# Eight-core decoder block: the chain of small steps behind attention, rewritten

## The chip, the cores and the metric

The kernel runs on the 8 cores of one Trainium2 chip, one program on all of them. Each core takes its own batch element as its own; for the router of the first expert layer it also works through the other seven. The metric is the device time in microseconds of the slowest core. Five engines work side by side on a core: PE (TensorE, matrix products), DVE (VectorE), ACT (ScalarE), POOL (GpSimd) and SP (SyncE, which here issues all transfers). They meet at semaphores.

## The reference

`x` is 8 x 256 tokens x 128 features. Six sublayers follow one another, each on a layer norm of `x` and added to it:

```python
x = x + minGRU(ln(x))             # log-space scan, 256 wide
x = x + cross_attention(ln(x), ctx, dist)   # 16 heads of 8, bias -log(dist)
x = x + moe(ln(x))                # 8 experts, top 2, capacity over all tokens, silu, + its input
x = x + gated_linear_attention(ln(x))       # state S = g*S + k v^T, phi = elu + 1
x = x + mlstm(ln(x), ctx, ctx)    # 4 heads of 32
x = x + moe2(ln(x))               # 8 experts, top 2, exact gelu, biases
```

The mLSTM sublayer, which the change touches most:

```python
igate = [q,k,v] @ ig_kernel + ig_bias;  fgate = [q,k,v] @ fg_kernel + fg_bias
log_fg = log_sigmoid(fgate);  cums = cumsum(log_fg)
log_D = cums[s] - cums[t] + ig[t]  (t <= s);  D = exp(log_D - max_log_D)
C = (q k^T / sqrt(32)) * D
normalizer = max(|sum(C)|, exp(-max_log_D))
h = (C / (normalizer + 1e-6)) @ v
hn = (h - mean(h)) * rsqrt(var(h) + 1e-6) * outnorm_weight    # per head
```

## The kernel before

Everything of a core's element fits in SBUF. 256 tokens are two tiles of 128 partitions. The work is written by hand as one ordered stream per engine. Up to about 261 us the streams of eight elements are interleaved by due times (`yield rnn_at(...)`, `proj_at(...)`, `unit_at(...)`): minGRU, projections, attention units and the router. In this part PE, ACT and DVE are all nearly full. `later_setup` (L1496 on DVE) is one of the pieces laid into it, near 155 us; it prepares weights of later layers.

Behind it, `combine`, `middle`, `tail` and `second_moe` run one after the other for the core's own element only, so each step waits for the one before:

- `combine`: experts' outputs are weighed and summed.
- `middle`, linear attention: `layer_norm` and `normalised` on DVE with POOL's power in between (`inverse_root`, L530), transpose on PE (`turn`, L815), copy on ACT (`turn_out`, L635), four products, `phi`, then for four pairs of state rows: PE spreads keys (`spread_k`, L1085) and queries (`spread_q`, L1093) over partitions, ACT copies (L760), POOL multiplies by the values (L604), DVE scans (L1570) and multiplies by the queries (L1576), PE folds (`fold`, L1101). `decay_l` is the scan's factor, half of tanh plus a half.
- `middle`, mLSTM: gates' product (L1129, L1130), then on DVE and ACT log-sigmoid of the forget gate (`fsum`, `fabs`, `fmin`, L1589 to L1592; `Exp` L765, `Ln` L767), a running sum, a running maximum (L1595 to L1599), PE spreads the negated maximum over 128 partitions with products of 4 rows (`row`, L1150), ACT takes exponentials (L775, L776), POOL cuts the triangle (L614), DVE multiplies with `q k^T` (L1610), PE makes the weighed values (`weigh_m`, L1155 to L1157; 12 products of 33 columns, the last column is the sum of the weights).
- `tail`: the norm per head on DVE (L1628 to L1656), with one power on POOL (L620).
- `second_moe`: eight experts, PE without a gap.

Float32 products are two instructions each, so ten products are x20 in a row of the profile. `keep_clock(n)` (L810) issues n products of zeros (128x128 by 128x256) whose result nobody reads. They stand in PE's queue like any other instruction, in the places where PE would idle in this part: 9 ahead of `turn(3)`, 6 ahead of `turn(4)`, 10 ahead of the row products, 5 and 9 in `tail`.

ScalarE evaluates functions from a table set that has to be loaded. Before the change these loads (ACT_TABLE_LOAD) are placed automatically, right ahead of the first function that needs another set.

Of the kernel before, what the change touches and what calls it, by code (L numbers as in the profile page):

```python
# [21 lines left out]
P = 128  # L22
# [86 lines left out]
def decoder(nc, a, out):  # L109
    with ExitStack() as ctx:  # L110
# [3 lines left out]
        def sig(name, per):  # L114
            return Signal(nc, ctx, name, per)
# [28 lines left out]
        warm = sb("warm", [P, 1])  # L144
# [132 lines left out]
        later_done = ctx.enter_context(nc.semaphore("later_done"))  # L277
        counting_set = ctx.enter_context(nc.semaphore("counting_set"))
# [74 lines left out]
        lin_vg = sig("lin_vg", 2)  # L353
# [274 lines left out]
        def _(act):  # L628

            act.wait_ge(consts_set, CONSTS)  # L630
            nc.scalar.activation(warm[:], tiny[:], ACT.Tanh)
# [5 lines left out]
            def rnn(k):  # L637
# [14 lines left out]
                if k == 0:  # L652

                    yield rnn_at(k, 0.62)
                    act.wait_ge(dist_loaded.sem, 16 * SLOTS)
                    for j in range(SLOTS):
                        nc.scalar.activation(nb[:, j], nb[:, j], ACT.Ln, bias=tiny[:, 0:1]).then_inc(log_dist.sem, 1)
                    nc.scalar.activation(warm[:], tiny[:], ACT.Tanh)
# [84 lines left out]
            def middle():  # L743
# [10 lines left out]
                nc.scalar.activation(gT, bank[6][:, 0:S], ACT.Tanh, bias=bg_half[:, 0:1], scale=0.5).then_inc(lin_vg.sem, 1)  # L754
                for i in range(1, HD // 2):
# [4 lines left out]
                    nc.scalar.copy(kb_copy[:, i % 2], bank[KEY_BANKS[i]][:].rearrange("p (r t) -> p r t", r=2)).then_inc(kb_copied.sem, 1)  # L760
                yield 0.46
                turn_out(4, bank[7], k)
                yield 0.505
                act.wait_ge(fabs_ready.sem, fabs_ready.at(k, 1))
# [16 lines left out]
            def second_moe():  # L781
                turn_out(5, bank[7], 0)
                act.wait_ge(route_in[1].sem, 1)
                nc.scalar.activation(ex[:], ex[:], ACT.Exp).then_inc(route_exp[1].sem, 1)
                for e in range(NE):
# [13 lines left out]
        def _(pe):  # L799
# [269 lines left out]
            def middle():  # L1069
# [3 lines left out]
                keep_clock(9)  # L1073
# [39 lines left out]
                spread_k(2)  # L1113
                spread_q(1)
                fold(0)
                spread_k(3)
# [9 lines left out]
                pe.wait_ge(ctx_loaded.sem, ctx_loaded.at(k, ctx_loaded.per))  # L1126
                pe.wait_ge(y_ready.sem, NE)
# [15 lines left out]
                for h in range(MH):  # L1143
# [6 lines left out]
                    nc.tensor.matmul(bank[5 + h // 2][:, half(h % 2)], row[:, h], mrow, start=True, stop=True).then_inc(mb_psum.sem, 1)  # L1150
# [58 lines left out]
        def _(dve):  # L1209
# [286 lines left out]
            def later_setup():  # L1496
# [3 lines left out]
                nc.vector.tensor_scalar(bg_half[:], bg_l[:], 0.5, None, ALU.mult).then_inc(later_done, 1)  # L1500
                nc.vector.tensor_copy(counting[:], earlier_and_ones[:]).then_inc(counting_set, 1)
# [37 lines left out]
            def middle():  # L1539
# [21 lines left out]
                dve.wait_ge(lin_vg.sem, lin_vg.at(k, 2))  # L1561
                link(nc.vector.tensor_scalar(decay_l, gT, 0.5, 0.5, ALU.mult, ALU.add))
# [26 lines left out]
                link(nc.vector.tensor_scalar(fsum, bank[3][32:32 + MH, 0:S], gbias[32:32 + MH, 0:1], None, ALU.add))  # L1589
                nc.vector.scalar_tensor_tensor(fabs, fsum, -1.0, fsum, ALU.mult, ALU.max).then_inc(fabs_ready.sem, 1)  # L1590
                nc.vector.tensor_scalar(fmin, fsum, 0.0, None, ALU.min)
                link(nc.vector.tensor_scalar(ig, bank[3][0:MH, 0:S], gbias[0:MH, 0:1], None, ALU.add))  # L1592
# [4 lines left out]
                link(nc.vector.tensor_tensor_scan(umax, u36[0:MH, :], u36[0:MH, :], -BIG, ALU.max, ALU.max))  # L1597
                nc.vector.tensor_scalar(mrow, umax, -1.0, None, ALU.mult).then_inc(m_ready.sem, 1)
# [14 lines left out]
            def tail():  # L1613
# [14 lines left out]
                mean = mark(nc.vector.tensor_reduce(mstat[:, 0], hb[:, :, 0:MD], AX_X, ALU.add))  # L1628
                weight = mark(nc.vector.tensor_copy(nrm_g, hb[:, :, MD]))
                after(mean)  # L1630
# [52 lines left out]
def _layout(inp):  # L1683
# [37 lines left out]
    for h in range(MH):  # L1721
        row[h, h] = 1
# [59 lines left out]
```

## Time and profile before

| what | value |
|---|---|
| median of 3 runs | 352.73 us (352.0 to 352.75) |
| the profiled execution, device time | 351.78 us |
| its span on the slowest core (core 3) | 350.0 us |
| spans of cores 0 to 7 | 349.3, 348.3, 347.8, 350.0, 348.3, 349.3, 349.7, 349.7 us |
| busy share, core 3: PE, DVE, ACT, POOL | 90%, 68%, 69%, 20% |
| chain that ended last: PE, DVE, ACT | 63%, 13%, 9% |

All rows come from this one execution. Times in them are microseconds from the start of the core's span; where a row is not of core 3, the group says so. An instruction group is written as line, engine, operation, output<-inputs, shape, count; in brackets stands how long its engine idled before it and what ended that. PE's ends are modelled, since its products overlap: what counts is the distance from start to start.

### The profile page before, as it was taken

The numbers are of one execution on the slowest core, as the hardware profiler recorded it, in microseconds if no ns is written. First come the engines' busy times: TensorE is split into PE (matmuls) and PEld (weight loads), VectorE is DVE, ScalarE is ACT, GpSimd is POOL, SyncE is SP. The second block draws the span as 40 slices with busy tenths as digits, with TensorE's granted clock in tenths as the row PEclk, the third lists the DMA queues.
The fourth block names the chain that finished last, engine by engine and source line by source line (L and its number), as shares of the span: only waits on it lengthen the run. The fifth ranks groups of instructions, "written<-read, shape, count | busy, mean of one in ns | idle before, by whom it ended". The sixth has DMA issues, their size and how long they took to land.

```text
span 350.0 us, 8391 instructions; the slowest of 8 cores (347.8 to 350.0 us)
## 1 busy us (share of the span) xinstructions
PE 316.4 (90%) x2823; PEld 255.3 (73%) x2823; DVE 238.1 (68%) x974; ACT 241.8 (69%) x559; POOL 69.6 (20%) x94
## 2 busy tenths in 40 slices
PE   5955498999999999999999999999988998898996
PEld 3643375787677877877877877788857786687996
DVE  4165568969989979988978987677638584454212
ACT  1583059999999899999989989987972214305451
POOL 4141232232350241213214113000000130120000
PEclk9698769999999999999999999999999999769999
DMA  6803705926717505705303404934040000000000
GB/s 168 286 1 90 164 3 147 276 79 158 191 51 159 142 12 131 188 21 129 70 1 104 96 1 114 239 90 120 0 122 3 0 0 2 0 0 2 2 2 15
DMA packets 26115, 29.57 MB, mean 84 GB/s; under 512 B 2764, under 2 KB 21460, under 8 KB 24792
## 3 DMA queue, kind: packets, MB, share of 16 engines
q1 hardware_dynamic: 26072, 29.03, 32.8%
q8 instruction: 23, 0.38, 0.5%
q14 instruction: 20, 0.16, 0.2%
HBM read 24.70 MB, written 4.33 MB: 83 GB/s over the span
## 4 chain that ended last, share of the span: by engine, by line
PE 63%; DVE 13%; ACT 9%; issue 7%; DMA 4%; POOL 1%; SPq 1%; DVEq 0%; ACTq 0%; POOLq 0%
PE bank L916 12%; PE bank L1001 8%; PE bank L938 8%; PE bank L836 6%; PE bank L897 5%; PE bank L810 5%; ACT prob L693 4%; PE bank L1185 4%; PE bank L1020 3%; DMA kr<-bounce_k 2%; PE bank L845 2%; PE bank L815 2%; DVE mix L1393 2%; DVE mix L1289 2%; DVE mix L1295 1%
## 5 line engine op out<-in xcount | busy, mean ns | idle before, releaser
L693 ACT ACTIVATE prob<-mix,mneg 128x256 f32<-128x256 f32 x256 | 120.4, 512 | 7.0 <-DVE mneg L1393 6.9
L1393 DVE CUSTOM_DVE_ANT_0 mix<-bank,nb 128x256 f32<-128x256 f32 x256 | 97.2, 418 | 20.4 <-PE bank L897 14.7
L916 PE MATMUL bank<-rnn_pack,prob 128*128 128x128 f32 x512 | 80.7, 280 | 0.1
L680 ACT COPY pT<-bank 128x512 f32<-128x512 f32 x112 | 65.2, 582 | 4.9 <-PE bank L916 4.4
L916 PEld LDWEIGHTS bank<-rnn_pack,prob 128*128 128x128 f32 x512 | 57.0, 141 | 14.7 <-issue 12.0
L897 PE MATMUL bank<-kr,qr 72*128 72x256 bf16 x256 | 49.6, 276 | 2.2 <-DMA kr<-bounce_k 2.0
L938 PE MATMUL bank<-pT,v_pad 128*32 128x128 f32 x1024 | 41.2, 278 | 3.1 <-ACT pT L680 3.0
L938 PEld LDWEIGHTS bank<-pT,v_pad 128*32 128x32 f32 x1024 | 24.3, 109 | 18.7 <-issue 10.6
L810 PE MATMUL bank<-idle_zeros 128*128 128x256 f32 x122 | 32.7, 424 | 2.2 <-POOL phalf L517 1.3
L836 PE MATMUL bank<-n_rnn_xnT,rnn_pack 128*128 128x256 f32 x96 | 31.5, 439 | 2.2 <-ACT mix L649 1.2
L897 PEld LDWEIGHTS bank<-kr,qr 72*128 72x128 bf16 x256 | 25.0, 100 | 8.9 <-DMA kr<-bounce_k 2.2
L1001 PE MATMUL bank<-w_down,hid 128*128 128x128 f32 x256 | 31.1, 275 | 0.0
L1001 PEld LDWEIGHTS bank<-w_down,hid 128*128 128x128 f32 x256 | 30.2, 192 | 0.4
L810 PEld LDWEIGHTS bank<-idle_zeros 128*128 128x128 f32 x122 | 25.8, 217 | 6.5 <-POOL phalf L517 1.3
L649 ACT ACTIVATE mix<-bank,b_rnn_half 128x256 f32<-128x256 f32 x48 | 21.0, 478 | 8.5 <-PE bank L836 8.1
L836 PEld LDWEIGHTS bank<-n_rnn_xnT,rnn_pack 128*128 128x128 f32 x96 | 18.3, 221 | 5.9 <-ACT mix L649 2.6
L792 ACT ACTIVATE hid<-bank,later_pack 128x256 f32<-128x256 f32 x32 | 13.1, 476 | 11.8 <-PE bank L1185 11.7
L1393 DVE DVE_READ_ACCUMULATOR2_ANT mneg<- 128x1 f32 x256 | 21.1, 83 | 0.0
L1675 DVE SCALAR_TENSOR_TENSOR x_e<-bank,gate,x_e 128x128 f32<-128x128 f32 x16 | 5.0, 347 | 20.1 <-PE bank L1001 20.1
L635 ACT COPY n_rnn_xnT<-bank 128x256 f32<-128x256 f32 x10 | 3.8, 380 | 20.1 <-PE bank L815 20.0
L563 POOL TENSOR_TENSOR mix<-mix,qk_p 128x512 f32<-128x512 f32 x7 | 8.1, 1161 | 47.5 <-DVE qk_p L1341 47.5
L845 PE MATMUL bank<-rnn_pack,mix 128*128 128x128 f32 x64 | 9.9, 303 | 8.1 <-DVE mix L1300 8.1
(254 smaller groups left out, 460.2 us busy)
## 6 DMA issues: line engine op xcount, KB each, us to landing
qr<-bounce_q SPq DMA_DIRECT2D x24, 192.0 KB
kr<-bounce_k SPq DMA_DIRECT2D x24, 192.0 KB
w_up<-in_w_up SPq DMA_DIRECT2D x8, 512.0 KB, 8.3
w_down<-in_w_down SPq DMA_DIRECT2D x8, 512.0 KB, 10.0
nb<-in_dist SPq DMA_DIRECT2D x8, 256.0 KB, 6.9
bounce_q<-qk_p SPq DMA_DIRECT2D x8, 192.0 KB, 2.4
bounce_k<-qk_p SPq DMA_DIRECT2D x8, 192.0 KB, 2.5
later_pack<-in_later_pack SPq DMA_DIRECT2D x1, 1028.5 KB
```

The lines of the kernel that those rows point to most:

```text
L649: last = nc.scalar.activation(dst[:, e], gate_bank(k, g)[:, e * S:(e + 1) * S], ACT.Tanh, bias=b_rnn_half[:, g * EH + e:g * EH + e + 1], s ...
L680: nc.scalar.copy(pT[:, unit % PT_RING], bank[TURN + unit % 2][:]).then_inc(pT_act.sem, 1)
L693: last = nc.scalar.activation(prob[:, unit % PROB_RING, j], sc[:, unit % SC_RING, j], ACT.Exp, scale=-1.0, bias=mneg[:, k % 2, col:col + 1])
L810: nc.tensor.matmul(bank[idle][:, 0:S], idle_zeros[:, 0:P], idle_zeros[:], start=True, stop=True)
L836: last = nc.tensor.matmul(gate_bank(k, g)[:, half(e)], w_rnn[:, c * P:(c + 1) * P], n_rnn.xnT[:], start=True, stop=True)
L845: last = nc.tensor.matmul(bank[RNN][:, tok(n)], hT[:, e, tok(n)], wd_rnn[:, e], start=(e == 0), stop=(e == EH - 1))
L897: last = nc.tensor.matmul(bank[SCORE + unit % 2][:, half(j)], qr[:, k % 2, h, tok(qt)], kr[:, k % 2, h, :], start=True, stop=True)
L916: last = nc.tensor.transpose(bank[TURN + unit % 2][:, tok(NT * j + kt)], prob[:, unit % PROB_RING, j, tok(kt)], ident[:])
L938: last = nc.tensor.matmul(bank[VALUE][g * GROUP:(g + 1) * GROUP, to:to + P], window, pT[:, unit % PT_RING, tok(NT * j + kt)], start=first, ...
L1001: last = nc.tensor.matmul(to[:, tok(n)], hid[:, e % HID_RING, c, tok(n)], w_down[:, e, c], start=(c == 0), stop=(c == FC - 1))
L1185: last = nc.tensor.matmul(bank[2 * (e % 2) + c2][:, half(c)], w_up[:, e, f:f + P], n_moe.xnT[:], start=True, stop=True)
L1393: last = nc.vector.tensor_tensor_reduce(sc[:, unit % SC_RING, j], bank[SCORE + unit % 2][:, j * S:(j + 1) * S], nb[:, k, qt], 1.0, BIG, AL ...
```

## The change

- **Tables.** Every table load of ScalarE is written by hand (`preload_act_table_set`): the set with tanh and exp at the start and after the logarithms of the distances, the set with both ln and exp behind the last key copy of the linear layer, gelu behind the router's `Exp`. Before, ln was loaded between `Exp` and `Ln` of the gates, and the exp set again after it. The first wait for constants and the warming `Tanh` calls are gone.
- **Linear layer.** `decay_l` is made by ACT instead of DVE. Key 3 is spread ahead of query 1 and of fold 0. `keep_clock(9)` becomes `keep_clock(7)`.
- **Gates.** ACT takes `Abs` with its bias straight from PSUM; `fsum` is gone and `fmin` is one instruction. The matrix `row` holds -1, so the negation `mrow` is gone and `umax` goes straight into the product.
- **Filler.** Three products of zeros, into bank 3, behind the last row product and ahead of the weighed values.
- **Values.** The context used as values is centred per head in `later_setup`, with one reduction and two updates on DVE; PE waits for that ahead of the gates.
- **Norm per head.** As the values have no mean, the mean and its subtraction go, and a copy from PSUM takes the place of the latter. Instead of dividing by the normalizer and then by the deviation, one power of (mean square + 1e-6 x normalizer squared) does both.

The diff, cut to its core:

```diff
@@ -627,8 +627,8 @@
-            act.wait_ge(consts_set, CONSTS)
-            nc.scalar.activation(warm[:], tiny[:], ACT.Tanh)
+            TANH_EXP, LN_EXP, GELU = "exp_and_others", "natural_log_exp_and_others", "gelu_and_others"
+            act.preload_act_table_set(TANH_EXP)
@@ -653,9 +653,10 @@
                     act.wait_ge(dist_loaded.sem, 16 * SLOTS)
+                    act.preload_act_table_set(LN_EXP)
...
                         nc.scalar.activation(nb[:, j], nb[:, j], ACT.Ln, bias=tiny[:, 0:1]).then_inc(log_dist.sem, 1)
-                    nc.scalar.activation(warm[:], tiny[:], ACT.Tanh)
+                    act.preload_act_table_set(TANH_EXP)
@@ -752,16 +753,22 @@
                 nc.scalar.activation(gT, bank[6][:, 0:S], ACT.Tanh, bias=bg_half[:, 0:1], scale=0.5).then_inc(lin_vg.sem, 1)
+                act.wait_ge(lin_vg.sem, 2)
+                act.wait_ge(gates_cut.sem, 1)
+                nc.scalar.activation(decay_l, gT, ACT.Identity, bias=phalf[:, 0:1], scale=0.5).then_inc(lin_vg.sem, 1)
...
                     nc.scalar.copy(kb_copy[:, i % 2], bank[KEY_BANKS[i]][:].rearrange("p (r t) -> p r t", r=2)).then_inc(kb_copied.sem, 1)
+                act.preload_act_table_set(LN_EXP)
...
                 yield 0.505
-                act.wait_ge(fabs_ready.sem, fabs_ready.at(k, 1))
+                act.wait_ge(gates_psum.sem, 1)
+                nc.scalar.activation(fabs, bank[3][32:32 + MH, 0:S], ACT.Abs, bias=gbias[32:32 + MH, 0:1]).then_inc(fabs_ready.sem, 1)
+                act.wait_ge(fabs_ready.sem, 1)
@@ -782,6 +789,7 @@
                 nc.scalar.activation(ex[:], ex[:], ACT.Exp).then_inc(route_exp[1].sem, 1)
+                act.preload_act_table_set(GELU)
@@ -1070,7 +1078,7 @@
                 yield 0.02
-                keep_clock(9)
+                keep_clock(7)
@@ -1111,9 +1119,9 @@
                 spread_k(2)
+                spread_k(3)
...
                 fold(0)
-                spread_k(3)
@@ -1124,6 +1132,7 @@
                 pe.wait_ge(ctx_loaded.sem, ctx_loaded.at(k, ctx_loaded.per))
+                pe.wait_ge(values_centred, NT)
@@ -1147,7 +1156,8 @@
                     pe.wait_ge(m_ready.sem, m_ready.at(k, 1))
-                    nc.tensor.matmul(bank[5 + h // 2][:, half(h % 2)], row[:, h], mrow, start=True, stop=True).then_inc(mb_psum.sem, 1)
+                    nc.tensor.matmul(bank[5 + h // 2][:, half(h % 2)], row[:, h], umax, start=True, stop=True).then_inc(mb_psum.sem, 1)
+                keep_clock(3, 3)
@@ -1498,6 +1508,12 @@
                 nc.vector.tensor_scalar(bg_half[:], bg_l[:], 0.5, None, ALU.mult).then_inc(later_done, 1)
+                dve.wait_ge(ctx_loaded.sem, 16 * (1 + NT))
+                link(nc.vector.tensor_reduce(mstat[:, 0], ctx_tok[:, :, :, 0:MD].rearrange("p n h d -> p (n h) d"), AX_X, ALU.add))
+                for n in range(NT):
+                    of_tile = mstat[:, 0, n * MH:(n + 1) * MH].unsqueeze(2).to_broadcast([P, MH, MD])
+                    nc.vector.scalar_tensor_tensor(ctx_tok[:, n, :, 0:MD], of_tile, -1.0 / MD, ctx_tok[:, n, :, 0:MD], ALU.mult, ALU.add
+                                                   ).then_inc(values_centred, 1)
@@ -1558,8 +1574,7 @@
                                         ALU.mult).then_inc(kv_ready.sem, 1)
-                dve.wait_ge(lin_vg.sem, lin_vg.at(k, 2))
-                link(nc.vector.tensor_scalar(decay_l, gT, 0.5, 0.5, ALU.mult, ALU.add))
+                dve.wait_ge(lin_vg.sem, 3)
@@ -1586,16 +1601,15 @@
                 dve.wait_ge(gates_psum.sem, gates_psum.at(k, 1))
-                link(nc.vector.tensor_scalar(fsum, bank[3][32:32 + MH, 0:S], gbias[32:32 + MH, 0:1], None, ALU.add))
-                nc.vector.scalar_tensor_tensor(fabs, fsum, -1.0, fsum, ALU.mult, ALU.max).then_inc(fabs_ready.sem, 1)
-                nc.vector.tensor_scalar(fmin, fsum, 0.0, None, ALU.min)
-                link(nc.vector.tensor_scalar(ig, bank[3][0:MH, 0:S], gbias[0:MH, 0:1], None, ALU.add))
+                nc.vector.tensor_scalar(ig, bank[3][0:MH, 0:S], gbias[0:MH, 0:1], None, ALU.add)
+                dve.wait_ge(fabs_ready.sem, 1)
+                link(nc.vector.tensor_scalar(fmin, bank[3][32:32 + MH, 0:S], gbias[32:32 + MH, 0:1], 0.0, ALU.add, ALU.min))
...
                 link(nc.vector.tensor_tensor(u36[0:MH, :], ig, fcum, ALU.subtract))
-                link(nc.vector.tensor_tensor_scan(umax, u36[0:MH, :], u36[0:MH, :], -BIG, ALU.max, ALU.max))
-                nc.vector.tensor_scalar(mrow, umax, -1.0, None, ALU.mult).then_inc(m_ready.sem, 1)
+                nc.vector.tensor_tensor_scan(umax, u36[0:MH, :], u36[0:MH, :], -BIG, ALU.max, ALU.max).then_inc(m_ready.sem, 1)
+                dve.wait_ge(m_ready.sem, 1)
@@ -1625,29 +1639,21 @@
-                mean = mark(nc.vector.tensor_reduce(mstat[:, 0], hb[:, :, 0:MD], AX_X, ALU.add))
                 weight = mark(nc.vector.tensor_copy(nrm_g, hb[:, :, MD]))
-                after(mean)
-                centred = mark(nc.vector.scalar_tensor_tensor(hc, per_head(mstat[:, 0]), -1.0 / MD, hb[:, :, 0:MD], ALU.mult, ALU.add))
+                copied = mark(nc.vector.tensor_copy(hc, hb[:, :, 0:MD]))
...
                 size = mark(nc.vector.scalar_tensor_tensor(nrm[:], nrm[:], -1.0, nrm[:], ALU.mult, ALU.max))
-                after(centred)
+                after(copied)
...
                 after(bounded)
-                inverse = mark(nc.vector.reciprocal(rn[:], nrm[:]))
+                floor = mark(nc.vector.scalar_tensor_tensor(rn_g, nrm_g, 1e-6, nrm_g, ALU.mult, ALU.mult))
                 after(summed)
-                after(inverse)
-                half = mark(nc.vector.scalar_tensor_tensor(mstat[:, 2], mstat[:, 1], 1.0 / MD, rn_g, ALU.mult, ALU.mult))
-                after(half)
-                whole = mark(nc.vector.tensor_tensor(mstat[:, 2], mstat[:, 2], rn_g, ALU.mult))
-                after(whole)
-                nc.vector.tensor_scalar(mstat[:, 2], mstat[:, 2], 1e-6, None, ALU.add).then_inc(hvar_ready.sem, 1)
-                scaled = mark(nc.vector.tensor_tensor(hc, hc, per_head(rn_g), ALU.mult))
-                after(scaled)
+                after(floor)
+                nc.vector.scalar_tensor_tensor(mstat[:, 2], mstat[:, 1], 1.0 / MD, rn_g, ALU.mult, ALU.add).then_inc(hvar_ready.sem, 1)
@@ -1719,7 +1725,7 @@
     for h in range(MH):
-        row[h, h] = 1
+        row[h, h] = -1
```

## Rows read from the trace of the kernel before

**Rows 1.** The page: its first line and the row of TensorE's granted clock (40 slices).

```profile
span 350.0 us, 8391 instructions; the slowest of 8 cores (347.8 to 350.0 us)
...
PEclk9698769999999999999999999999999999769999
```

**Rows 2.** Chain of waits, behind attention: start, us, what.

```profile
269.61 3.88 PE bank L810 x18
...
294.38 1.28 ACT L767
...
298.49 1.10 PE bank L1150 x4
...
307.60 8.40 PE bank L810 x28
```

**Rows 3.** Timeline ahead of the linear layer: start, us, engine, line, operation.

```profile
272.10 0.60 DVE L1244 TENSOR_SCALAR n_rnn_xn<-x_mid,n_rnn_mv,n_rnn_rstd 128x128 f32<-128x128 f32 x2 [0.84 <-POOL n_rnn_rstd L530]
...
273.33 0.38 PE L815 MATMUL bank<-rnn_pack,n_rnn_xn 128*128 128x128 f32 x2
```

**Rows 4.** Timeline of the linear layer: scans 0 and 3.

```profile
278.60 1.27 DVE L1570 TENSOR_TENSOR_SCAN mix<-bank,mix 128x256 f32<-128x256 f32 x2
...
284.67 1.27 DVE L1570 TENSOR_TENSOR_SCAN mix<-bank,mix 128x256 f32<-128x256 f32 x2 [0.28 <-POOL mix L604]
```

**Rows 5.** Gates: two timeline rows, then the filler's line (first and last start).

```profile
292.99 0.47 DVE L1589 TENSOR_SCALAR mix<-bank,gbias 4x256 f32<-4x256 f32 x1 [2.11 <-PE bank L1130]
...
295.68 0.41 ACT L767 ACTIVATE mix<-mix 4x256 f32<-4x256 f32 x1
...
L810 PE MATMUL bank<-idle_zeros x20: 379/379/483, 293.8 to 298.0; 128*128 128x256 f32 x20
```

**Rows 6.** Timeline of the weighed values: three of core 3, then two of core 2.

```profile
301.66 2.40 DVE L1610 SCALAR_TENSOR_TENSOR mix<-bank,mix 128x384 f32<-128x384 f32 x4 [1.11 <-POOL mix L614]
...
302.27 0.63 PE L1155 MATMUL bank<-ctx_tok,mix 128*128 128x33 f32 x2 [1.39 <-DVE mix L1610]
...
306.99 0.61 PE L1157 MATMUL bank<-ctx_tok,mix 128*128 128x33 f32 x2
...
301.25 0.41 PE L1155 MATMUL bank<-ctx_tok,mix 128*128 128x33 f32 x2 [1.39 <-DVE mix L1610]
...
301.94 0.39 PE L1155 MATMUL bank<-ctx_tok,mix 128*128 128x33 f32 x2
```

**Rows 7.** Stretch, us, PE busy (count), clock: core 0 twice, core 3, core 2.

```profile
299.00:300.00 1.00, 1.00 (x7) 1.00 0.00 0
300.00:301.00 1.00, 0.51 (x2) 0.54 0.00 0
...
301.00:302.00 1.00, 0.00 (x0) 0.92 0.00 0
...
302.00:303.00 1.00, 1.00 (x8) 0.67 0.00 0
```

**Rows 8.** Timeline of the tail and of the transpose behind it.

```profile
307.64 0.42 DVE L1628 TENSOR_REDUCE mstat<-bank 128x8 f32<-128x256 f32 x1 [3.57 <-PE bank L1157]
...
310.30 1.74 POOL L620 TENSOR_TENSOR mstat<-mstat,mhalf 128x8 f32<-128x8 f32 x1 [6.89 <-DVE mstat L1648]
...
314.96 0.60 DVE L1244 TENSOR_SCALAR n_moe_xn<-x_e,n_moe_mv,n_moe_rstd 128x128 f32<-128x128 f32 x2 [0.81 <-POOL n_moe_rstd L530]
...
315.84 0.38 PE L815 MATMUL bank<-rnn_pack,n_moe_xn 128*128 128x128 f32 x2
```

**Rows 9.** Timeline in attention, behind `later_setup`.

```profile
155.73 0.43 DVE L1393 CUSTOM_DVE_ANT_0 mix<-bank,nb 128x256 f32<-128x256 f32 x1 [0.22 <-DVE gk L1508]
...
157.28 0.38 PE L897 MATMUL bank<-kr,qr 72*128 72x256 bf16 x2
```

**Rows 10.** The context tile's transfers: issue took ns, first and last start; landing.

```profile
L495 SPq DMA_DIRECT2D ctx_tok<-in_ctx x2: 432/1770/3108, 63.3 to 63.8; - x2
...
DMA to landing us min/median/max: 8.9/9.4/9.9
```

**Rows 11.** Timeline of core 7: its first row products.

```profile
299.09 1.10 PE L1150 MATMUL bank<-mix,row 4*128 4x256 f32 x4
```

More of the change, by code:

```diff
@@ L143, in decoder @@
         tiny = sb("tiny", [P, 1])
-        warm = sb("warm", [P, 1])
         idle_zeros = sb("idle_zeros", [P, S])
@@ L277, in decoder @@
         later_done = ctx.enter_context(nc.semaphore("later_done"))
+        values_centred = ctx.enter_context(nc.semaphore("values_centred"))
         counting_set = ctx.enter_context(nc.semaphore("counting_set"))
@@ L352, in decoder @@
         phi_ready = sig("phi_ready", 2)
-        lin_vg = sig("lin_vg", 2)
+        lin_vg = sig("lin_vg", 3)
         kb_copied = sig("kb_copied", HD // 2 - 1)
```

## The prediction

> **What bounds the kernel now.** I read the cores first, then the page, the chain of waits, the timeline of the stretch that the chain names, and last TensorE's clock by stage on all cores. The cores end between 347.8 and 350.0 us [rows 1]; the slowest one is the time. On the page PE is the bound nearly everywhere and its clock is at 9 tenths or more in all slices from the seventh on, but for two near the end, with 7 and 6 [rows 1]. The attention part (to about 261 us) is hardly touched; all that the change moves lies in the 55 us behind it, where one small step follows another. There the chain has three kinds of links. One is real work. One is the table load of ScalarE ahead of `Ln`, 1.28 us [rows 2]. One is filler: zero products issued to keep the clock. Filler stands in PE's own queue, so whatever lies behind it waits until it is through. On the chain it is seen twice: 3.88 us ahead of the transpose at 273.5, and 8.40 us that end at 316.0 [rows 2]. This is what to keep in mind: a step that gets faster ahead of filler gains only up to the end of the filler.
>
> **The change, part by part** (core 3, the slowest).
>
> (a) Two filler products less ahead of the linear layer. The normalised tile is written at 272.10 + 0.60 = 272.70, yet the transpose starts at 273.33, behind 18 filler instructions of 0.216 us each [rows 2, 3]. With 14 the filler ends 0.86 us earlier, ahead of the tile, so the tile becomes the bound: 272.76 in place of 273.33, less 0.05 that a first product costs after idling. Gain 0.5 us.
>
> (b) Decay gate on ACT, key 3 spread earlier. The first scan starts at 278.60, right behind the gate's 0.42 us on DVE; the values' product that comes before the gate on DVE is over at 278.25, so scan 0 can start 0.33 earlier [rows 4]. ACT makes the gate at about 276.9, when it has nothing else to do. The next scans then meet POOL's product of key 1 and PE's query 1, which now stands behind key 3 in PE's queue, so at scan 1 only 0.03 of the 0.33 is left. Scan 3 waited 0.28 for POOL [rows 4]. In the new order its copy on ACT comes 1.9 us earlier (one fold and one query spread, 0.9 and 0.86, are no longer ahead of it on PE), POOL's product ends at about 283.3, and the wait is gone. Gain 0.28 + 0.03 to 0.33 + 0.28: I take 0.35.
>
> (c) Gates of the mLSTM. Seen alone this is the largest cut: fsum and fabs on DVE (0.47 + 0.42) become one `Abs` on ACT (some 0.46), the table load of 1.28 moves into ACT's idle time ahead of the layer norm, and the sign change (0.28) goes into the matrix of ones. The chain from the gates' product to the row maximum gets shorter by 0.45 + 1.30 + 0.31 = 2.1 us. But PE issued 20 filler instructions right ahead of the row products, and the last of them starts at 298.0 and ends at 298.2, while the row products start at 298.49 [rows 2, 5]. They can gain 0.3 at most, and 0.1 if the change of weights costs what it costs elsewhere. I take 0.2; the other 1.9 us are hidden behind filler that the change leaves in place. The Trainium skill (page "ScalarE: Activation LUTs", section "What ACT_TABLE_LOAD costs") adds a drain of about 1.4 us to each load. Here `Ln` starts 0.02 us behind the load [rows 2, 5], so the drain isn't seen; counting it would only lengthen what is hidden.
>
> (d) Three filler products (1.3 us at full clock) behind the row products, to bridge the gap of 1.39 us ahead of the weighed values. This is where the money is. The weighed values take 0.43 us a pair at half clock [rows 6] (12 pairs from 302.27, the last at 306.99), and 0.23 at full clock (core 2: three pairs in 0.69) [rows 6]. 12 x 0.20 = 2.4 us if the clock is held through them. DVE hands over a head every 0.6 us, 2.40 for four [rows 6], so it would not hold them up. Is the clock held? The clock by stage says when it falls from 2.4 to 1.2 GHz: in core 0 at 300.08, while PE is 100% busy with row products of 4 rows each; in core 3 at 301.84, with PE idle, in core 2 at 302.34, in the weighed values already [rows 7]. Counted from each core's first row product the eight falls lie 2.1 us behind it (cores 0 and 6), 3.0, 3.4, 3.6, 4.4, 4.7 and 4.9 (core 2, the last). So the clock can fall while PE does nothing but row products, and in two cores of eight it fell before the place of the new filler, in another two or three within what the filler itself needs. Filler that comes after them can't help a core like 0 or 6, and the row products stay as they are. I take it that three to four cores in ten still lose the clock before the weighed values. With eight cores, and the slowest one counting, that is nearly always one of the late ones.
>
> (e) Norm of the mLSTM. From the first reduction at 307.64 to POOL's power at 310.30 it took 2.66 us [rows 8]. Now: copy of the weights 0.11, copy of the values, squares and sum 0.46 each, one short step 0.17 and the gap 0.1 to 0.15: 1.82. Gain 0.84 on DVE. POOL's 1.74 stays. But on core 3 the next transpose started at 315.84, 0.28 behind its tile, because of the 14 filler products [rows 8]; at half clock they take 12 us and are still the bound when DVE gets faster. Where the clock has fallen the gain is 0 to 0.84, and I take 0.3; where it is held it is all 0.84.
>
> (f) Centring of the values: one reduction (0.42) and two updates of 128x128 (0.27 each) with a link, 1.0 us more of DVE between two score units at 155.4. PE's next score product that needs DVE is at 157.28, and DVE frees its bank at about 156.5, so 0.8 of the 1.0 is covered at that unit [rows 9]. Bounds 0 and 1.0; I take 0.2 lost, since PE has no idle time there to win it back. The two loads that it now waits for landed by 74 us [rows 10].
>
> Sum where the clock still falls on the late cores: -0.5 - 0.35 - 0.2 - 0.3 + 0.2 = -1.15 us.
>
> **From the profiled execution to the median.** It took 351.78 us, 1.78 over its span, and the median of the runs is 352.73. The difference has a reason in the trace: core 7 is the latest at the row products (299.09 against 298.49 for core 3) [rows 2, 11] but its clock fell at 4.7 us, late, so that it gave up less in the weighed values and ended at 349.7. Had it fallen as in core 3, it would have ended near 350.6, which is 352.4. So the usual slowest core is a late one whose clock falls early; for it the sum gives 352.73 - 1.15 = 351.6. In some executions all the late cores will hold, as more of them can than before; that takes off another 0.2: **351.4**.
>
> **The rivals.**
> - *The filler holds the clock everywhere.* Then -0.5 - 0.35 - 0.2 - 2.4 - 0.84 - 0.2 + 0.2 = -4.3: 348.4. But the 14 filler products then end 6.05 us after the weighed values and the transpose comes about 7.1 after them, so PE idles for a microsecond just ahead of the last experts, and there the clock may go instead: up to 1.7 us for the first up products. So 348.4 to 350.1. The Trainium skill (page "TensorE: Matmul & The Clock Gate", closing table) advises to leave no long gaps between bursts of matmuls; by that rule closing the gap is enough and this case holds. Cores 0 and 6 speak against it [rows 7]. Chance 0.17.
> - *Nothing measurable*, 352.1 to 353.3: the centring stalls attention by its full 1.0 and the tail gives nothing. Chance 0.12.
> - *Slower.* Where the clock falls in the row products, the six new filler instructions run at half clock, 2.6 us in place of 1.3. They end 4.9 us behind the first row product, but head 0 is ready at 3.8: the weighed values of that core start 1.1 later. With the full 1.0 of the centring: -1.05 + 1.1 + 1.0 = +1.05, so 353.8. It decides from the point where the clock falls before the first filler product of one of the two latest cores. The first half is likely in some cores; both together are not. Chance 0.07.
> - *The hand-written loads do nothing* is part of my forecast already: their 1.9 us are hidden.
>
> **How the numbers follow.** Forecast 351.4, chance 0.64 (350.8 to 352.0). Faster by over 0.2%, 0.7 us, which is about what a measurement of this kernel can tell from no change: 0.64 + 0.17 = 0.81; within it 0.12; slower 0.07. The range goes from 349.3, inside the case of a held clock, to 352.7, and leaves out about two in ten.
>
> **What would show it.** The load ahead of `Ln` is gone and the row maximum is ready before PE's filler ends, with the row products right behind the filler (c). The transpose of the linear layer follows its tile at once (a). The clock by stage on eight cores (d): some cores at half clock when the weighed values begin, at 0.43 a pair, others at 0.23. POOL's power starts 1.8 us behind the first copy (e). I am wrong if no core has fallen before the weighed values: then 348 to 350. I am also wrong if PE waits for DVE by more than 0.5 us near 157 us, or if the cores lose the clock ahead of the last experts.

## The result, and the profile after

The kernel after the change takes **351.33 us** (median of 6 runs, 350.84 to 351.77), the one before 352.50 (6 runs beside them, 352.00 to 352.75): a ratio of 0.9969, 95% interval 0.9956 to 0.9982. That is 1.2 us or 0.3% less, and the forecast was 351.4. In some executions the cores of one die show a lower clock, whatever the kernel, and take longer; times, ratios and means here and below leave those out. The profiled execution took 350.84 us. Its slowest core is core 6; core 3 is next with 348.6, and core 4 ends first. The page, its first line and TensorE's clock in 40 slices, as in [rows 1]:

```profile
span 349.1 us, 8391 instructions; the slowest of 8 cores (344.5 to 349.1 us)
...
PEclk9988559999999999999999999999999999779999
```

The slowest core still shows the two slices at 7 tenths near the end: on this core the clock was lost as before. The cores now lie 4.6 us apart, where it was 2.2. The chain of waits of core 6 (start, us, what), to be held against [rows 2]:

```profile
281.32 0.89 PE bank L1109 x8
...
293.09 4.51 PE bank L818 x20
297.60 1.06 PE bank L1159 x4
...
299.96 2.35 PE bank L818 x6
...
307.27 7.87 PE bank L818 x28
```

The table load (1.28 us) and the filler ahead of the transpose of the linear layer (3.88 us) are off the chain. Behind the linear layer three pieces of filler (L818) stand on it: the 10 products ahead of the row products, the new 3 behind them, and the 14 of the tail. The new ones take 2.35 us here, where they take 1.46 at full clock (experiment 2), because the clock falls to half within them.

**Steps (a) and (b)**, timeline of core 6 (start, us, engine, line, operation, idle time before in brackets), to be held against [rows 3, 4]:

```profile
272.19 0.60 DVE L1254 TENSOR_SCALAR n_rnn_xn<-x_mid,n_rnn_mv,n_rnn_rstd 128x128 f32<-128x128 f32 x2 [0.84 <-POOL n_rnn_rstd L530]
...
272.85 0.44 PE L823 MATMUL bank<-rnn_pack,n_rnn_xn 128*128 128x128 f32 x2
...
276.46 0.48 ACT L758 ACTIVATE bank<-mix,phalf 128x256 f32<-128x256 f32 x1
...
277.90 1.27 DVE L1585 TENSOR_TENSOR_SCAN mix<-bank,mix 128x256 f32<-128x256 f32 x2
...
280.29 2.50 POOL L604 TENSOR_TENSOR mix<-mix 128x512 f32<-128x512 f32 x2 [0.39 <-ACT mix L764]
...
281.10 1.28 ACT L765 ACT_TABLE_LOAD   x1
```

The transpose starts 0.66 us behind the start of its tile instead of 1.23. The gate is made on ACT at 276.46, and POOL makes two products without a pause, so that the fourth scan waits for nothing. The load of the table with `Ln` (L765) lies in idle time of ACT.

**Step (c)**, the same view, to be held against [rows 5] and the row products of [rows 2]; the last three rows are step (d):

```profile
292.24 0.47 ACT L770 ACTIVATE mix<-bank,gbias 4x256 f32<-4x256 f32 x1 [1.21 <-PE bank L1139]
...
293.02 4.58 PE L818 MATMUL bank<-idle_zeros 128*128 128x256 f32 x20
...
294.86 0.68 DVE L1611 TENSOR_TENSOR_SCAN mix<-u 4x256 f32<-4x256 f32 x1
...
297.53 1.13 PE L1159 MATMUL bank<-mix,row 4*128 4x256 f32 x4
...
299.89 2.42 PE L818 MATMUL bank<-idle_zeros 128*128 128x256 f32 x6
...
302.10 0.47 PE L1165 MATMUL bank<-ctx_tok,mix 128*128 128x33 f32 x2
```

The row maximum is there at 294.86 + 0.68 = 295.54, and the row products that need it start at 297.53. In between PE works off filler: 2.0 us of the shorter gates chain come to nothing.

**The clock** (stretch, us, PE busy and its count, granted clock), rows of cores 7, 6 and 0, then core 1, to be held against [rows 7]:

```profile
298.00:299.00 1.00, 1.00 (x4) 0.65 0.00 0
...
300.00:301.00 1.00, 1.00 (x4) 0.72 0.00 0
...
314.00:316.00 2.00, 2.00 (x6) 0.52 0.00 0
...
314.00:316.00 2.00, 2.00 (x11) 1.00 0.00 0
```

Counted from a core's first row product the clock fell from 2.4 to 1.2 GHz at 2.25 and 2.32 us (cores 2 and 7), at 2.83 and 2.91 (cores 3 and 6), and at 15.7 (cores 0 and 4). Ahead of that PE had waited 1.07 us for the tile of the transpose, and the last experts' up products had begun at 15.4. In cores 1 and 5 it did not fall before their last instruction, 48 us behind the first row product. The new filler starts 2.36 us behind the first row product. So in two cores the clock was gone before it, in two it fell within it, and PE was 100% busy in all four.

**Step (e)**, tail of core 6, timeline, to be held against [rows 8]:

```profile
307.09 8.06 PE L818 MATMUL bank<-idle_zeros 128*128 128x256 f32 x28
...
307.31 0.17 DVE L1642 COPY nrm<-bank 128x8 f32<-128x8 f32 x1 [4.03 <-PE bank L1167]
...
309.15 1.75 POOL L620 TENSOR_TENSOR mstat<-mstat,mhalf 128x8 f32<-128x8 f32 x1 [6.53 <-DVE mstat L1656]
...
313.81 0.61 DVE L1254 TENSOR_SCALAR n_moe_xn<-x_e,n_moe_mv,n_moe_rstd 128x128 f32<-128x128 f32 x2 [0.82 <-POOL n_moe_rstd L530]
...
314.98 0.38 PE L823 MATMUL bank<-rnn_pack,n_moe_xn 128*128 128x128 f32 x2
```

From the first copy to POOL's power it is 1.84 us instead of 2.66. Yet the tile is written at 314.42 and the transpose starts at 314.98, behind filler at half clock.

**Step (f)**, the centring within attention, timeline, to be held against [rows 9]:

```profile
154.61 0.40 DVE L1512 TENSOR_REDUCE mstat<-ctx_tok 128x8 f32<-128x256 f32 x1
...
155.05 0.49 DVE L1515 SCALAR_TENSOR_TENSOR ctx_tok<-mstat,ctx_tok 128x128 f32<-128x128 f32 x2
...
156.46 0.42 DVE L1403 CUSTOM_DVE_ANT_0 mix<-bank,nb 128x256 f32<-128x256 f32 x1 [0.21 <-DVE gk L1524]
```

**Where the time went.** Two stretches can be compared core by core. From the first weight scaling of `later_setup` to the first rank product (behind attention) it is 107.00 to 107.01 us on all cores before, and 107.22 to 107.25 after: +0.24. From that rank product to the last instruction it is 87.7 to 89.0 us before (core 3, the slowest: 88.89). After, it goes with the clock:

| cores | TensorE's clock behind the row products | us | against 88.89 |
| --- | --- | --- | --- |
| 3, 6 | falls in the new filler, is away for 10 us | 87.91, 87.87 | -1.0 |
| 0, 4 | held, lost in the last experts' first up products | 86.19, 86.17 | -2.7 |
| 2, 7 | falls ahead of the filler, is back within the weighed values | 85.82, 85.88 | -3.0 |
| 1, 5 | held | 84.53, 84.53 | -4.4 |

The time of the kernel is that of the slowest core, and here that is still one of the first row.

### The profile page after: what moved, and what is told of

Read it like the earlier page. It is cut to its first block, busy times and chain, and to the rows that moved or that the text cites. A ratio compares the mean times of both kernels' runs of the same rounds, so it can differ in the third digit from the quotient of the medians.

```text
span 349.1 us, 8391 instructions; the slowest of 8 cores (344.5 to 349.1 us)
## 1 busy us (share of the span) xinstructions
PE 319.0 (91%) x2825; PEld 256.4 (73%) x2825; DVE 236.4 (68%) x969; ACT 241.4 (69%) x558; POOL 69.9 (20%) x94
## 4 chain that ended last, share of the span: by engine, by line
PE 66%; DVE 12%; ACT 8%; issue 7%; DMA 4%; POOL 1%; SPq 1%; DVEq 0%; ACTq 0%; POOLq 0%
PE bank L924 12%; PE bank L1009 8%; PE bank L946 8%; PE bank L844 6%; PE bank L905 6%; PE bank L818 6%; ACT prob L694 4%; PE bank L1195 4%; PE bank L1028 3%; DMA kr<-bounce_k 2%; PE bank L853 2%; PE bank L823 2%; DVE mix L1299 2%; ACT pT L681 1%; DVE n_rnn_xn L1254 1%
## 5 line engine op out<-in xcount | busy, mean ns | idle before, releaser
L818 PE MATMUL bank<-idle_zeros 128*128 128x256 f32 x124 | 34.1, 431 | 2.2 <-POOL phalf L517 1.3
L818 PEld LDWEIGHTS bank<-idle_zeros 128*128 128x128 f32 x124 | 25.9, 216 | 6.7 <-POOL phalf L517 1.3
```

The source lines that it names most:

```text
L818: nc.tensor.matmul(bank[idle][:, 0:S], idle_zeros[:, 0:P], idle_zeros[:], start=True, stop=True)
```

## Experiments

Each ran in five rounds beside the kernel before, whose median was 352.23 us beside the first four, 352.32 beside the next four and 352.15 beside the last two. A time is the median of 3 to 12 runs, clocks and stretches are those of one profiled execution with its eight cores. "At +2.3" means 2.3 us behind the core's first row product. A mean over the cores is that of all eight spans in all the runs compared (348.9 us for the kernel before, beside the first four as beside the next four); it moves less by chance than the slowest core does.

**1. The kernel after without the bridge**

```diff
                     nc.tensor.matmul(bank[5 + h // 2][:, half(h % 2)], row[:, h], umax, start=True, stop=True).then_inc(mb_psum.sem, 1)
-                keep_clock(3, 3)
```

> The changed kernel without the three filler products ahead of the weighed values. Theory: the filler comes too late on the cores whose clock falls during the row products, and one of them is nearly always the slowest; so it is worth little: 0.2 to 0.4 us slower than the changed kernel, 351.5 to 351.8, while the mean over the cores rises by 1 us or more, because without it all eight cores run the weighed values at half clock, wholly or in part. Rival (the filler holds the clock where it counts): taking it out costs the whole 2.4 us, near 353.5. Second rival (it is in the way): faster by up to 1 us.

Measured: 351.52 us, ratio 0.998 (0.9964 to 0.9996). The clock fell on all eight cores, at +2.6 to +5.5, and the weighed values took 3.55 to 4.93 us from the first product to the last. Core 5, timeline:

```profile
302.40 0.63 PE L1164 MATMUL bank<-ctx_tok,mix 128*128 128x33 f32 x2 [1.52 <-DVE mix L1623]
...
307.54 2.91 PE L818 MATMUL bank<-idle_zeros 128*128 128x256 f32 x6
```

The mean over the cores is 348.45 us, against 347.15 with the bridge. So the bridge is worth 1.3 us on the average core. On the slowest, which in the profiled execution of either kernel is a core without its clock, it is worth 0.2 us by the medians and 0.4 by the ratios, too little to be told from nothing.

**2. Row products of 128 rows**

```diff
-        row = sb("row", [MH, MH, P])
+        row = sb("row", [P, MH, P])
...
-                    nc.tensor.matmul(bank[5 + h // 2][:, half(h % 2)], row[:, h], umax, start=True, stop=True).then_inc(mb_psum.sem, 1)
+                    nc.tensor.matmul(bank[5 + h // 2][:, half(h % 2)], row[:, h], mix[:, 6 * S:7 * S], start=True, stop=True).then_inc(mb_psum.sem, 1)
```

The other 124 rows of `row` are zeros; the slice of `mix` is the tile whose first four rows are `umax`.

> The changed kernel with the row products made over 128 partitions instead of 4: the other 124 rows of the matrix are zero and meet finite values, so the result is the same, and a product takes the same time. Theory: the clock falls while only products of 4 rows run; with 128 rows no core falls before the weighed values, they go at 0.23 us a pair on all cores, and the time is 349.0 to 349.7, the rest of the gain being cut by cores that lose the clock ahead of the last experts. Rival (the shape does not matter, the fall comes from the gaps or the chain of small steps): three or four cores in ten still fall before the weighed values, 351.0 to 351.6.

Measured: 349.75 us, ratio 0.9929 (0.9904 to 0.9954), just above what was expected. No core lost its clock before +6.2, when the weighed values are nearly through; they took 2.59 to 2.80 us on all eight. Core 1, timeline, then its clock by stretch:

```profile
298.42 1.03 PE L1159 MATMUL bank<-mix,row 128*128 128x256 f32 x4
...
300.58 1.46 PE L818 MATMUL bank<-idle_zeros 128*128 128x256 f32 x6
...
302.26 0.41 PE L1165 MATMUL bank<-ctx_tok,mix 128*128 128x33 f32 x2 [0.22 <-DVE mix L1624]
```

```profile
301.00:302.00 1.00, 1.00 (x5) 1.00 0.00 0
...
314.00:316.00 2.00, 2.00 (x5) 0.50 0.00 0
```

The products take no longer with 128 rows than with 4 (four instructions in 1.03 us, 1.13 in the change), the filler takes 1.46 us at full clock, and then PE waits for DVE, as it should. Now the other loss shows: on cores 1, 2, 6 and 7 the clock falls at +15.2 to +16.0, and the last experts' first up products take 1.7 us longer.

**3. Less filler ahead of the row products**

```diff
-                keep_clock(10)
+                keep_clock(6)
```

> The changed kernel with 6 filler products instead of 10 ahead of the row products. Theory: the row maximum is ready some 2.0 us before the filler ends, so four products less bring the row products forward by 1.7 us on every core: 349.5 to 349.9. Rival (the filler is needed for the clock): more cores fall before the weighed values, and the time stays within 0.4 of the changed kernel or rises.

Measured: 349.60 us, ratio 0.9926 (0.9901 to 0.9951). From the rank product to the first row product it is 34.57 us instead of 36.28, which is -1.71 on every core. Four cores fell ahead of their weighed values (+2.3 to +3.7) and the rest did not before +7.3, as with ten. So most of the time that filler had hidden can be had for one number, and no more cores lost the clock early than with ten.

**4. Both, and two more tail products**

```diff
-                keep_clock(10)
+                keep_clock(6)
...
-                keep_clock(9)
+                keep_clock(11)
```

on top of the edit of experiment 2.

> All three together: row products over 128 partitions, 6 filler products ahead of them, and 11 instead of 9 in the tail, so that it reaches up to the transpose ahead of the last experts at full clock. Theory: no core falls from the gates to the last experts, -1.7 for the shorter filler, -2.4 for the weighed values, -0.5 for the tail, and up to 1.7 less at the last experts: 346.5 to 347.6, with a mean clock above 0.99 behind 60 us on all cores. Rival: one of the three gives back what another gains (longer filler in the tail gates the transpose when a core is at half clock): 348.5 or more.

Measured: **347.23 us** (346.65 to 347.67, four runs), ratio 0.9858 (0.9827 to 0.9888): faster than both kernels, by 5.0 us and by some 4. Core 6, one of its two slowest (344.9), timeline:

```profile
294.04 2.86 PE L818 MATMUL bank<-idle_zeros 128*128 128x256 f32 x12
...
295.88 0.68 DVE L1611 TENSOR_TENSOR_SCAN mix<-u 4x256 f32<-4x256 f32 x1
...
296.73 1.08 PE L1159 MATMUL bank<-mix,row 128*128 128x256 f32 x4
...
310.69 0.44 PE L823 MATMUL bank<-rnn_pack,n_moe_xn 128*128 128x128 f32 x2 [0.21 <-DVE n_moe_xn L1254]
...
312.05 3.70 PE L1195 MATMUL bank<-n_moe_xnT,w_up 128*128 128x256 f32 x16
```

The filler ends about when the row maximum does (296.56), and the row products start 0.17 behind it. No core lost the clock for the last experts. On cores 3 and 5 it fell at +6.4 and +6.8 and the longer tail filler then held the transpose back: 8.25 and 8.48 us from the first step of the tail to the transpose, 7.17 elsewhere.

**5. The bridge alone, on the kernel before**

```diff
+                keep_clock(3, 3)
```

behind its row products (L1150).

> The kernel before with the three filler products behind the row products and nothing else of the change. Theory: it can only help cores whose clock has not fallen by the end of the row products; on those the weighed values go from 4.9 to 2.6 us, while a core that falls earlier starts them up to 1.1 us later. The slowest core is nearly always one of the latter, and the two effects nearly cancel: within 0.4 us of the kernel before, although the mean span of the cores falls by about 1 us. Rival (the filler carries the change's gain): 1 us or more faster.

Measured: 351.93 us, ratio 0.9993 (0.9963 to 1.0022): not to be told from none. The mean over the cores is 348.04, against 348.87 of the runs beside it. In the profiled execution six cores held their clock to the end of the weighed values (2.59 us) and two fell. Core 4 fell at +2.03 and its bridge, timeline, ran at half clock:

```profile
297.98 1.10 PE L1150 MATMUL bank<-mix,row 4*128 4x256 f32 x4
...
300.54 2.93 PE L810 MATMUL bank<-idle_zeros 128*128 128x256 f32 x6
303.26 0.39 PE L1156 MATMUL bank<-ctx_tok,mix 128*128 128x33 f32 x2
```

Its weighed values start at +5.28, where cores that held theirs start at +3.77: the loss that the rival "slower" had named.

**6. The centring alone, on the kernel before**

```diff
+                dve.wait_ge(ctx_loaded.sem, 16 * (1 + NT))
+                link(nc.vector.tensor_reduce(mstat[:, 0], ctx_tok[:, :, :, 0:MD].rearrange("p n h d -> p (n h) d"), AX_X, ALU.add))
+                for n in range(NT):
+                    of_tile = mstat[:, 0, n * MH:(n + 1) * MH].unsqueeze(2).to_broadcast([P, MH, MD])
+                    nc.vector.scalar_tensor_tensor(ctx_tok[:, n, :, 0:MD], of_tile, -1.0 / MD, ctx_tok[:, n, :, 0:MD], ALU.mult, ALU.add
+                                                   ).then_inc(values_centred, 1)
```

PE waits for it ahead of the gates, as in the change. The norm behind it is left as it was, so it subtracts a mean that is now zero.

> The kernel before with the values centred ahead of time and nothing else (the norm still takes the mean away, which is now zero, so the result is the same). Theory: the 0.24 us by which attention got longer in the changed kernel, from the first weight scaling near 154 us to the first rank product near 261, are the price of these three DVE instructions: 107.24 instead of 107.00 on every core, and the time 0.2 slower. Rival (the 0.24 come from the tables or from the code's layout): 107.0.

Measured: 352.10 us, ratio 1.0009 (0.9985 to 1.0033). The stretch in attention is 107.22 to 107.25 us on all eight cores. So the 0.24 us are the centring's, and what comes behind attention doesn't change.

**7. Tables and gates alone, on the kernel before**

```diff
-                nc.vector.scalar_tensor_tensor(fabs, fsum, -1.0, fsum, ALU.mult, ALU.max).then_inc(fabs_ready.sem, 1)
+                nc.scalar.activation(fabs, bank[3][32:32 + MH, 0:S], ACT.Abs, bias=gbias[32:32 + MH, 0:1]).then_inc(fabs_ready.sem, 1)
...
-                nc.vector.tensor_scalar(mrow, umax, -1.0, None, ALU.mult).then_inc(m_ready.sem, 1)
...
-        row[h, h] = 1
+        row[h, h] = -1
```

with the tables loaded by hand as in the change.

> The kernel before with the hand-written table loads and the shorter gates chain and nothing else. Theory: the row maximum comes 2.0 us earlier, but PE's ten filler products still stand ahead of the row products, which come 0.2 us earlier: 0.2 us faster in the median, not told apart from the kernel before. Rival (the chain of small steps is the bound, as the chain of waits shows it): 2 us faster, near 350.3.

Measured: 352.35 us, ratio 1.0009 (0.9986 to 1.0032). From the rank product to the row product it is 37.13 us instead of 37.35. Core 3, timeline:

```profile
292.86 4.58 PE L815 MATMUL bank<-idle_zeros 128*128 128x256 f32 x20
...
294.71 0.68 DVE L1601 TENSOR_TENSOR_SCAN mix<-u 4x256 f32<-4x256 f32 x1
...
297.37 1.13 PE L1155 MATMUL bank<-mix,row 4*128 4x256 f32 x4
...
301.32 0.64 PE L1160 MATMUL bank<-ctx_tok,mix 128*128 128x33 f32 x2 [1.50 <-DVE mix L1614]
```

The row maximum is ready at 295.39 and PE does nothing with it until 297.37. A cut of 2.1 us has become 0.22. And of these, little is left one step on: the weighed values start 3.94 us behind the row products on all eight cores, where it was 3.78, because ACT's first exponential that reads the row products comes at +1.91 instead of +1.76. Why it does stays open. So this version brings the weighed values forward by no more than 0.05 us.

**8. The same with less filler**

```diff
-                keep_clock(10)
+                keep_clock(6)
```

> As the run before, with 6 filler products instead of 10 ahead of the row products. Theory: what was hidden shows now: the row products come 1.9 us earlier than in the kernel before, and the time is 1.7 to 2.0 us shorter, since the clock falls where it fell. Rival (the shorter filler makes the clock fall earlier and gives it back): less than 1 us.

Measured: 350.65 us, ratio 0.995 (0.9932 to 0.9968), 1.7 us less than before, at the lower edge of what was expected. The stretch is 35.40 us (-1.94). Core 3, timeline:

```profile
294.18 2.86 PE L815 MATMUL bank<-idle_zeros 128*128 128x256 f32 x12
...
296.03 0.68 DVE L1601 TENSOR_TENSOR_SCAN mix<-u 4x256 f32<-4x256 f32 x1
...
296.97 1.13 PE L1155 MATMUL bank<-mix,row 4*128 4x256 f32 x4
```

Now the filler ends at about 297.0 and the maximum at 296.71. Experiments 7 and 8 differ in nothing but four filler products, and the cut appears. All eight cores fell, at +2.7 to +5.3, as without a bridge before.

**9. 128 rows without the bridge**

The edits of experiments 1 and 2 together.

> The kernel after with row products of 128 rows and without the three filler products behind them. It tells which of the two holds the clock, the rows or the closed gap. Theory A (products of 4 rows are what lets the clock fall; a gap of 1.4 us alone is harmless): no core falls before its weighed values begin at 3.9 us, and the weighed values take 2.6 to 2.8 us on at least six cores of eight, as with the filler; time 349.7 to 350.2, beside 349.75 with both. Theory B (each of the two takes part of it): the clock falls within the weighed values, at 4 to 5.5 us behind the first row product, on half of the cores or more; weighed values of 3.5 to 4.6 us there, time 350.6 to 351.3. Theory C (only the gap counts): all cores fall as without the filler and with 4 rows, at 2.6 to 5.5 us, time 351.5. I hold B likelier than A.

Measured: 350.44 us, ratio 0.9953 (0.9924 to 0.9982). Core 4 fell at +4.24, five at +5.65 to +6.13, two at +6.4; the weighed values took 4.59, 2.88 to 3.31 and 2.59 to 2.66 us. Core 4, clock by stretch:

```profile
300.00:301.00 1.00, 0.00 (x0) 1.00 0.00 0
301.00:302.00 1.00, 0.57 (x5) 0.92 0.00 0
```

The time lies between the ranges of theories A and B, and the weighed values took less than B has; the falls are those of B: rows and gap both count. With 4 rows and no bridge all eight fell, from +2.6 on; 128 rows alone put the fall off by some microseconds, but on six cores still within the weighed values; and only both together keep it for nearly all of them on all eight (experiment 2). These are eight cores a time, but the other profiled executions bear it out. With the bridge and 4 rows (the change, experiments 3 and 5) 10 of 24 cores had fallen by +4.2, with the bridge and 128 rows (experiments 2, 4 and 10) none of 24 had by +6.2.

**10. Experiment 4 with the tail filler left at 9**

> The fastest version (wide rows, 6 filler products ahead of them) with the 9 tail products of the kernel after in place of 11; it tells what the longer tail filler does. Theory A (it closes the gap ahead of the last experts): with 9 some cores fall just ahead of the last experts again, as four of eight did with wide rows alone, and lose 1.7 us in the first up products; time 347.9 to 348.7. Theory B (it is not needed): no core loses them, and a core that fell briefly is gated by the filler for 0.5 and not for 1.2 us; time 346.7 to 347.2, beside 347.2 with 11. I hold A likelier.

Measured: 347.56 us (346.71 to 348.50, three runs), ratio 0.9841 (0.9772 to 0.9911). Core 7, the slowest (346.8), timeline:

```profile
310.88 0.44 PE L823 MATMUL bank<-rnn_pack,n_moe_xn 128*128 128x128 f32 x2 [1.07 <-DVE n_moe_xn L1254]
...
312.25 5.39 PE L1195 MATMUL bank<-n_moe_xnT,w_up 128*128 128x256 f32 x16
```

PE idles 1.07 us ahead of the transpose, and the 16 up instructions take 5.39 us where core 6 of experiment 4 needed 3.70. Four cores of eight (1, 3, 6, 7) lost the clock there, at +16.0 to +16.3. With 11 products PE idled 0.21 us ahead of the transpose (experiment 4, core 6), and no core lost it. So the mechanism is the one of theory A. But the time lies between the ranges of A and B, and the two versions can't be told apart in it: the means over the cores are 344.11 (standard error 0.2) and 343.98 (0.1). What the longer filler saves at the experts it takes back, in part, on cores whose clock falls ahead of it.

## Why the prediction was right

The time was right (351.4 against 351.33), and so was the reason for a small gain: the chain got shorter ahead of filler, and the clock still fell on the cores that count. The closeness of the total is in part luck, as (d) shows. The sizes one by one:

- (a) forecast -0.5. The transpose follows its tile's start by 0.66 instead of 1.23: -0.57.
- (b) forecast -0.35. From ACT's first copy to the start of the last fold it is 12.66 us instead of 12.97: -0.31.
- (c) forecast -0.2 with 1.9 hidden. Measured -0.21 with 2.0 hidden. Experiments 7 and 8 show that it is the filler that hides it. Behind the row products another 0.16 goes, since the weighed values start at +3.94 instead of +3.78 (experiment 7); so 0.05 was left where the sum had 0.2. The table load at 281.10 costs nothing where it now stands. The Trainium skill ("ScalarE: Activation LUTs", "What ACT_TABLE_LOAD costs") adds a drain to each load; none showed before [rows 2, 5], and where the load now stands, in idle time, none could show.
- (a), (b) and (c) together are, at the row products, 36.28 us from the rank product to the row product, where it was 37.35: -1.07 on every core, against a sum of -1.05.
- (d) forecast: the clock is lost ahead of the weighed values on three to four cores in ten, for nothing. It was four of eight. But the step was mis-sized. Where the clock falls, the three products are no neutral filler: at half clock they put off the weighed values to +4.57 and +4.64 on cores 6 and 3, and to +5.1 on cores 2 and 7, from +3.94 where the clock held. The tails of cores 6 and 3 start 9.78 and 9.85 us behind the row products. On the cores of experiment 1 that fell as early, without the bridge, they start at 9.31, and on core 3 before at 9.15. So the bridge cost such a core 0.5 us, for which the sum had nothing; I had kept that loss for the rival "slower". In all, a core like core 3 gained 0.76 (1.0 behind attention less 0.24), and not 1.15.
- The median gained 1.2. That leaves 0.4 for the executions in which the slowest core holds its clock, where I had allowed 0.2; that this is the reason is not shown, since only one execution was profiled. So a sum that was 0.4 too large, an allowance that was 0.2 too small and a start of 352.73 that was 0.2 too high came out within 0.1 of the time.
- (e) forecast 0.84 on DVE and 0.3 where the clock has fallen. Measured 2.66 to 1.84, so 0.82; first step of the tail to transpose 7.17 on held cores, and 7.67 and 7.60 on cores 6 and 3, where core 3 had 8.20 before: 0.5 to 0.6, which is 0.2 to 0.3 more than the sum had.
- (f) forecast +0.2. Measured +0.24, and experiment 6 shows it alone.

For a core that keeps its clock throughout the rival had 4.3 us, 0.2 of which none of its parts names; cores 1 and 5 gained 4.36 behind attention, less 0.24: 4.1. Its second half, the clock lost ahead of the last experts for up to 1.7 us, came true on cores 0 and 4: 86.18 against 84.53. The prediction had named a clock lost there as a sign of being wrong; it came, but on two cores that did not set the time.

The cause of the fall is shown as far as the experiments go: 4 rows in place of 128 in products of the same duration (experiment 2 against the change, 9 against 1), and the idle time behind them (1 against the change, 9 against 2). The Trainium skill ("TensorE: Matmul & The Clock Gate", "Why this matters for your kernels") advises against long gaps between bursts of matmuls. Here a gap of only 1.4 to 1.5 us made a difference (experiments 1 and 9), and cores 2 and 7 fell with no gap at all. Not settled is why a given core falls in one execution and not in the next.

## What to carry to other kernels

Filler that keeps TensorE's clock has to be taken along in every edit ahead of it: it stands in PE's queue like real work, and a chain that gets 2 us shorter gains next to nothing until the filler is cut by as much. Ask of each product that is to hold the clock how many rows it uses, and not only how long it takes: padding the operand of four small products with zeros was worth some 1.5 us on top of the change, which itself had brought 1.2. And with eight cores, look at all of them: a change can take 1.8 us off the mean core (348.9 to 347.15) and show 1.2 in the time, as the one that missed out sets it.

## What the runs showed of the hardware that was not expected

- The clock fell with PE 100% busy. On cores 2 and 7 it went from 2.4 to 1.2 GHz in the second pair of 4-row products, 2.25 and 2.32 us behind the first. The same four products with 128 rows, no longer in time, kept it past +6.2 on eight cores of eight, with the same bridge behind them.
- Three filler products take 1.46 us at full clock and 2.93 at half: what is meant to hold the clock costs most where it comes too late.
- The stretch in attention, 107 us of five interleaved engines, is the same to 0.03 us on all cores of the kernels before and after (to 0.08 in the experiments). The cores' ends differ by the part ahead of it and by the clock behind it. So a stretch between two fixed instructions shows 0.24 us in one execution, where the interval of the kernel's time in experiment 6 is 0.8 us to either side.
